# Fused attention and FFN kernel: interleaved stack rows, reordered loads, and setup work redistributed among engines and phases

### What does this kernel compute?

```python
def cond(x, cs, ...):                                   # attention A
    q, k, v = heads(x @ Wqkv.T + bqkv)                  # 16 heads of 16
    attn = softmax(q @ k.T / sqrt(HD))
    coh = sigmoid(tanh(concat(x, cs) @ Wc1.T + bc1) @ Wc2.T + bc2)
    mod = attn * coh[..., None]
    mod = mod / (mod.sum(-1, keepdims=True) + 1e-08)
    fp = layernorm(relu(cs @ We1.T + be1) @ We2.T + be2) * ln_g + ln_b   # the field
    fa = softmax(fp @ pe.T)
    mod = (1.0 - fi) * mod + fi * fa[:, None, :, None]
    return (mod @ v) @ Wout.T + bout
def attn(x, ...):                                       # attention B
    q, k, v = heads(x @ in_proj_w.T + in_proj_b)
    s = where(j > i, -inf, q @ k.T * d ** -0.5)
    return (softmax(s) @ v) @ out_proj_w.T + out_proj_b
x = x + attn(cond(x, cond_256, ...), ...)
xf = ifft(fft(quat(x), axis=1) * gate, axis=1).real
xr = hamilton(q_left_n, hamilton(xf, q_right_conj))     # linear in x
return x + ifft(fft(xr) @ w_freq, axis=-1).real + bias  # linear in x
```

### What does the change do?

Rows of a slot are no longer 16 neighbouring partitions but every sixth partition (slot, slot+6, ...), in Q and K alike. K's parts are copied ahead of Q's, each on its own wait. The field's loads come ahead of the first stack, and the late loads ahead of the second half of batch 1's stack. The copies of w2v, w2qk, FA, UT and NT from PSUM go from VectorE to ScalarE, with a semaphore of their own. The products for w2qk move from the start into step -1, where the field's first product comes ahead of the small bias products; the first spectral product and the rotation coefficients move from step 0 to the end of step -1, and the projections of batch 2 go later in step 0. Semaphore counts follow and are mostly left out here.

```diff
@@ stack (SyncE), and alike in stack_low (GpSimd)
-                    sp.wait_ge((high, mid)[part][n], 2 * (b + 1))
                     if part == 0:
                         at_least(sp, t_mm[n], SCORES[n] * (b - 1))
-                    for _, slot, name in (move for move in STACK if move[0] == part):
-                        sp.dma_start(att[name][slot_of][slot * HD:(slot + 1) * HD, :, :],
-                                     att["part"][b % len(att["part"])][:, "QK".index(name), part, :]
-                                     ).then_inc(stacked[n][slot_of], 16)
+                    for c, name in enumerate("KQ"):
+                        sp.wait_ge((high, mid)[part][n], 2 * b + c + 1)
+                        for _, slot, _ in (move for move in STACK if move[0] == part and move[2] == name):
+                            sp.dma_start(att[name][slot_of][slot:SHIFT:SLOTS, :, :],
+                                         att["part"][b % len(att["part"])][:, "QK".index(name), part, :]
+                                         ).then_inc(stacked[n][slot_of], 16)
@@ SyncE's queue
             load(FIRST_LOADS)
+            load(FIELD_LOADS)
             stack("A", 0, (0, 1))
             stack("A", 1, (0,))
-            load(FIELD_LOADS)
+            load(LATE_LOADS)
             stack("A", 1, (1,))
-            load(LATE_LOADS)
@@ ScalarE
+            def spectral_out(n):
+                act.wait_ge(mm_set, 14 + n)
+                act.activation((UT, NT)[n][:].rearrange("p k e -> p (k e)"), side[n][:], ACT.Copy).then_inc(act_cp, 1)
...
             gate_exp(0)
+            act.wait_ge(mm_set, 5)
+            act.activation(w2v[:].rearrange("p k e -> p (k e)"), scoreT[0][:], ACT.Copy).then_inc(act_cp, 1)
+            for m in range(KT):
+                act.wait_ge(mm_set, 6 + m)
+                act.activation(w2qk[:, m, :], weighed[m][:], ACT.Copy).then_inc(act_cp, 1)
...
+            for n in (0, 3, 1, 2):
+                act.wait_ge(mm_set, 10 + n)
+                act.activation(FA[:, 2 * n:2 * n + 2, :].rearrange("p b s -> p (b s)"), FIELD_BANKS[n][:],
+                               ACT.Copy).then_inc(act_cp, 1)
             act.wait_ge(vconsts, 5)
             for s in STEPS:
                 for k in range(SCORE_A):
+                    if s == 0 and k in (0, 5):
+                        spectral_out(k // 5)
...
-                        stored, mids = ((2, 4), (8, 10)) if s == 0 else ((5, 8), (12, 14))
+                        stored, mids = ((7, 10), (12, 14)) if s == 0 else ((5, 8), (12, 14))
@@ VectorE
-            folded_qk()
...
                     if s == 0:
-                        if k == 1:
-                            rotations()
                         if k in (3, 5, 12, 14):
                             sum_x((3, 5, 12, 14).index(k))
                         if k in (6, 8):
                             rotation_rows((6, 8).index(k))
-                        if k == 10:
-                            spectral_out(0)
-                        if k == 15:
-                            spectral_out(1)
...
                     if k == 2 and there(s + 1):
                         store_max("A", s + 1)
+                        if s == -1:
+                            rotations()
@@ TensorE, setup_start
-                loaded("woutn", "win_qk")
-                for m in range(KT):
-                    product(weighed[m][:], [(w["woutn"][:, k, cut(m)], w["win_qk"][:, k, :])
-                                            for k in range(KT)]).then_inc(mm_set, 1)
                 gate_logits(0)
@@ TensorE, field_k: k == 0 is now the product with we2 alone; the bias products follow
+                if k == 1:
+                    loaded("bout", "win_v", "win_qk")
+                    for m in range(2 * KT):
+                        product(weighed[1][:, m:m + 1], [(w["win_qk"][:, n, cut(m)], w["bout"][:, n:n + 1]) for n in range(KT)])
...
-                if k in (1, 2):
+                if k in (2, 3):
...
+                if k in (4, 5):
+                    m = k - 4
+                    if m == 1:
+                        pe.wait_ge(cp_set, 2)
+                    product(weighed[m][:], [(w["woutn"][:, n, cut(m)], w["win_qk"][:, n, :])
+                                            for n in range(KT)]).then_inc(mm_set, 1)
@@ TensorE, the order of steps
                     if s == 0:
                         if k < 4:
-                            project_a(2, k // 2, k % 2)
-                        if k in (4, 6, 7, 8):
-                            spectral(0, (4, 6, 7, 8).index(k))
-                        if k in (10, 11, 12, 14):
-                            spectral(1, (10, 11, 12, 14).index(k))
+                            spectral(1, k)
+                        if k in (6, 7):
+                            project_a(2, 0, k - 6)
+                        if k in (8, 10):
+                            project_a(2, 1, k // 2 - 4)
...
                         turn_max("A", s + 1)
+                    if s == -1 and k in (1, 2, 3, 4):
+                        spectral(0, k - 1)
```

More of the change, by code:

```diff
@@ L193, in program @@
         cp_set = sem("cp_set")
+        act_cp = sem("act_cp")
         dve_set = sem("dve_set")
@@ L280, in _ @@
             load(FIRST_LOADS)
+            load(FIELD_LOADS)
             stack("A", 0, (0, 1))
             stack("A", 1, (0,))
-            load(FIELD_LOADS)
+            load(LATE_LOADS)
             stack("A", 1, (1,))
-            load(LATE_LOADS)
             for s in STEPS:
                 if s == 1:
-                    sp.wait_ge(cp_set, 20)
+                    sp.wait_ge(cp_set, 11)
                     one_rows_b()
@@ L367, in stack_low @@
                     if part == 2:
-                        pool.dma_start(att[name][b % 2][slot * HD:(slot + 1) * HD, :, :],
+                        pool.dma_start(att[name][b % 2][slot:SHIFT:SLOTS, :, :],
                                        att["part"][b % len(att["part"])][:, "QK".index(name), part, :]
@@ L404, in _ @@
                     if s == 3:
-                        pool.wait_ge(cp_set, 20)
+                        pool.wait_ge(cp_set, 11)
                     residual(s - 3)
@@ L633, in _ @@
             dve.tensor_scalar(bv_sum[:], w["cols"][:, 6:8], float(S), None, ALU.mult).then_inc(vconsts, 1)
-            def folded_qk():
-                for m in range(KT):
-                    dve.wait_ge(mm_set, 3 + m)
-                    dve.tensor_copy(w2qk[:, m, :], weighed[m][:]).then_inc(cp_set, 1)
             def field_k(k):
                 if k == 1:
-                    dve.wait_ge(mm_set, 6)
+                    dve.wait_ge(mm_set, 3)
                     dve.wait_ge(ld["ln"], 16)
@@ L657, in field_k @@
                     dve.tensor_scalar(fst[:, 3:4], fst[:, 1:2], LN_EPS, None, ALU.add).then_inc(dve_set, 1)
+                    dve.wait_ge(mm_set, 4)
                     dve.wait_ge(ld["binqk"], 16)
                     dve.wait_ge(ld["binv"], 16)
-                    dve.tensor_tensor(b2qk[:], scoreT[1][:, E:E + 2 * KT], w["binqk"][:], ALU.add)
-                    dve.tensor_tensor(b2v[:], scoreT[1][:, E + 2 * KT:E + 3 * KT], w["binv"][:], ALU.add).then_inc(cp_set, 1)
+                    dve.tensor_tensor(b2qk[:], weighed[1][:, 0:2 * KT], w["binqk"][:], ALU.add)
+                    dve.tensor_tensor(b2v[:], weighed[1][:, 2 * KT:3 * KT], w["binv"][:], ALU.add).then_inc(cp_set, 1)
                 if k == 3:
-                    dve.wait_ge(mm_set, 7)
-                    dve.tensor_copy(w2v[:, :, :], scoreT[0][:]).then_inc(cp_set, 1)
-                    dve.wait_ge(cp_set, 4)
+                    dve.wait_ge(cp_set, 2)
                     for n in range(KT):
@@ L676, in field_k @@
                     dve.wait_ge(mm_set, 8)
-                    dve.tensor_copy(fpT[:].rearrange("p k b -> p (k b)"), weighed[0][:, 0:KT * NB]).then_inc(cp_set, 1)
+                    dve.tensor_copy(fpT[:].rearrange("p k b -> p (k b)"), scoreT[1][:, 0:KT * NB]).then_inc(cp_set, 1)
                 if k == 9:
@@ L687, in field_k @@
                     c.then_inc(cp_set, 1)
[L688 to L691, removed]
             def rotations():
@@ L730, in sum_x @@
                 dve.tensor_reduce(xsum[:, 2 * n:2 * n + 2, :], x[:, 2 * n:2 * n + 2], AX.X, ALU.add).then_inc(x_sum, 1)
-            def spectral_out(n):
-                dve.wait_ge(mm_set, 14 + n)
-                dve.tensor_copy((UT, NT)[n][:], side[n][:]).then_inc(cp_set, 1)
             def store_sum_v():
@@ L867, in normalise_a @@
                     dve.wait_ge(vs_sb, 1)
+                    dve.wait_ge(act_cp, 7)
                     at_least(dve, v_mm["B"], b)
@@ L998, in project_a @@
                             pe.wait_ge(m_sb["B"], b - 3)
+                        elif b == 2:
+                            pe.wait_ge(act_cp, 8)
                         else:
@@ L1006, in project_a @@
                         else:
-                            pe.wait_ge(m_sb["A"], b - 1)
```

(55 more changed lines are left out.)

### What does the profiler show before the change?

The page is one execution under the profiler, slowest core; times in us unless marked ns, Lnnn a source line. Parts: engine busy times, 40 slices in busy tenths (PEclk is TensorE's granted clock), DMA queues, the critical chain, the costliest instruction groups (busy, mean ns, idle before and its releaser), DMA issues.

```text
span 452.9 us, 7780 instructions
## 1 busy us (share of the span) xinstructions
PE 375.2 (83%) x2922; PEld 257.4 (57%) x2930; DVE 297.8 (66%) x601; ACT 220.7 (49%) x446; POOL 165.2 (36%) x254
## 2 busy tenths in 40 slices
PE   4840964999998799899989999998989898959853
PEld 3710712768666465667766766776657554636432
DVE  7220285896458756968887796878788655576550
ACT  2610000650384177487657747765845685604630
POOL 1760000230243145363626455462703444713630
PEclk9975565999999899999999999999999998996986
DMA  7699900009096596948668493938661092390010
GB/s 239 82 113 262 224 1 13 1 18 123 4 146 89 61 116 80 123 58 98 95 94 103 53 165 53 123 63 129 78 75 50 5 141 55 49 139 2 3 46 23
DMA packets 34360, 38.46 MB, mean 85 GB/s; under 512 B 6988, under 2 KB 29900, under 8 KB 34324
## 3 DMA queue, kind: packets, MB, share of 16 engines
q1 hardware_dynamic: 31268, 28.80, 45.8%
q0 software_dynamic: 3056, 9.18, 11.0%
HBM read 9.35 MB, written 2.10 MB: 25 GB/s over the span
## 4 chain that ended last, share of the span: by engine, by line
PE 58%; DVE 19%; DMA 8%; issue 5%; ACT 4%; SPq 4%; POOL 0%; ACTq 0%; DVEq 0%; POOLq 0%
PE side L987 13%; PE weighed L1194 9%; PE scoreT L1156 6%; PE side L1108 6%; PE score L1126 5%; PE side L976 5%; PE scoreT L976 4%; DMA w_bout<-bout_in 4%; DVE nmaxB L787 4%; SPq L252 3%; PE scoreT L1174 3%; PE score L1142 3%; DVE invA L839 3%; DVE nmaxA L787 2%; DMA QB<-partB 2%
## 5 line engine op out<-in xcount | busy, mean ns | idle before, releaser
L474 ACT ACTIVATE prob<-scoreT 128x512 f32<-128x512 f32 x224 | 131.0, 599 | 125.7 <-PE scoreT L1174 68.9
L787 DVE TENSOR_REDUCE nmaxA<-score 128x2 f32<-128x512 f32 x128 | 85.8, 685 | 65.7 <-PE score L1126 64.7
L787 DVE TENSOR_REDUCE nmaxB<-score 128x2 f32<-128x512 f32 (+1 forms) x96 | 65.2, 684 | 25.3 <-PE score L1142 24.3
L338 POOL TENSOR_SCALAR_AFFINE_SELECT prob<-prob 128x256 f32<-128x256 f32 (+1 forms) x96 | 45.9, 485 | 83.3 <-ACT prob L474 82.0
L1126 PE MATMUL score<-KA,QA 96*128 96x256 bf16 x256 | 51.6, 286 | 9.9 <-DVE nmaxA L787 6.4
L1156 PE MATMUL scoreT<-QA,KA 98*128 98x256 bf16 x256 | 49.3, 276 | 6.7 <-DMA QA<-shiftA 4.0
L987 PE MATMUL side<-oA,w2qk 128*128 128x256 f32 x128 | 35.3, 402 | 9.8 <-DVE oA L869 9.6
L1142 PE MATMUL score<-KB,QB 96*128 96x128 bf16 (+1 forms) x256 | 38.6, 254 | 3.0 <-DMA QB<-partB 1.9
L987 PE MATMUL side<-x,w_wqk 128*128 128x256 f32 x128 | 35.6, 413 | 6.5 <-DMA x<-xT_in 6.5
L1156 PEld LDWEIGHTS scoreT<-QA,KA 98*128 98x128 bf16 x256 | 21.9, 98 | 32.1 <-issue 14.9
L1174 PE MATMUL scoreT<-QB,KB 98*128 98x256 bf16 (+1 forms) x256 | 37.9, 253 | 2.1 <-ACT prob L474 1.7
(11 more groups left out here) (175 smaller groups left out, 608.5 us busy)
## 6 DMA issues: line engine op xcount, KB each, us to landing
KA<-partA SPq DMA_DIRECT2D x40, 128.0 KB, 7.0
QA<-partA SPq DMA_DIRECT2D x40, 128.0 KB, 7.0
KB<-partB SPq DMA_DIRECT2D x40, 128.0 KB, 5.4
QB<-partB SPq DMA_DIRECT2D x40, 128.0 KB, 5.8
x<-xT_in POOLq DMA_DIRECT2D x8, 256.0 KB, 15.4
xres<-xo_in POOLq DMA_DIRECT2D x6, 256.0 KB, 7.9
y_out_dram<-ybuf POOLq DMA_DIRECT2D x5, 256.0 KB, 6.0
QA<-partA POOLq DMA_DIRECT2D x8, 128.0 KB, 5.5
```

What stands on the lines that cost most here:

```text
L338: pool.affine_select(out=block, in_=block, compare_op=ALU.is_ge, fill=0.0, base=0, pattern=[[0, 2 if i < 4 else 4], [1, P]], channel_multi ...
L474: act.activation(prob[unit % 2][:, at:at + 2 * S], scoreT[k % 2][:], ACT.Exp, scale=SCALE).then_inc(t_exp[n], 1)
L787: dve.tensor_reduce(to, score[k % 2][:].rearrange("p (h s) -> p h s", s=cols), AX.X, ALU.max, negate=True).then_inc(s_max[n], 1)
```

### What were the times without the change?

| what | value |
|---|---|
| time, median of 3 runs | 454.4 us (452.9 to 454.89) |
| time of the profiled execution | 454.71 us |
| its span in the trace | 452.9 us |
| TensorE matmul busy | 375.2 us (83%) |
| VectorE busy | 297.8 us (66%) |
| ScalarE busy | 220.7 us (49%) |
| GpSimd busy | 165.2 us (36%) |
| mean granted TensorE clock | 0.92 of full |
| DMA moved | 38.46 MB, 34360 packets, mean 85 GB/s |

### What happened to the run time?

Change in run time: -6.1%.

The changed kernel takes 426.29 us (median of 4 runs, 424.64 to 427.99) where the kernel before took 454.21 us in the same comparison: the ratio is 0.9389, with a 95% interval of 0.9344 to 0.9434. Ratios here are formed without disturbed runs, so a ratio need not equal the quotient of two medians, and gains told with a ratio are worked out from it. The profiled execution has a span of 426.3 us, against 452.9 us before.

A forecast was written before the change was run, and what follows sets the result against it. Before step 0 no engine was taken to bind: the DMA queue held TensorE 14.0 us on bout's load. The terms 14 + 3 + 4 + 3 + 3 = 27 us led from 454.4 to about 427.5; predicted 428 us, between 417 and 441.

The forecast's parts named there:

- The wait for bout goes, 14 us: Before step 0: with the field's loads queued before the stacks, TensorE's 14.0 us wait for bout's load goes entirely.
- Batch 0's scores start earlier, 3 us: Batch 0's stack: rows over 96 partitions raise 104 GB/s if neighbouring partitions are the limit, K before Q; 3 us.
- Step -1 gets 4 us shorter: Step -1, 30 us: less idling ahead and w2v and FA copied by ScalarE take 4 us off, despite added w2qk products.
- The part that was laid to less idling: Step -1: less idling ahead of it, after a clock of 0.56; part of the 4 us, not sized alone.
- the spectral product fills the wait for the shift rows: Before step 0: the spectral product fills the wait for the shift rows, given as 1.90 us.
- Step 0 gets 3 us shorter: Step 0, 36.4 of 40 us busy: sheds one spectral product and the rotation work, perhaps 3 us shorter.
- Nothing is won in the middle: Middle steps: TensorE is busy 39.44 of 41 us, so stack copies are off the path and nothing is won.
- The tail gains 3 us: Tail: one stack copy takes 9.59 us on the chain; interleaving and the earlier K may give 3 us.
- The way to lose: Middle: interleaved rows slow copies, stacks land late, 5 us in each of six steps, near 470 us; chance of slower 0.06.

### Why was the prediction right in its sum, and where a step missed?

**The main cause** is on the DMA side. With the three DMA edits alone (interleaved rows, K copied ahead of Q, and the new queue order with the field's loads ahead of the stacks) the kernel took 429.0 us against 454.3 us. By its ratio (0.9437) that is 25.6 us, where the whole change brings 27.8 us (0.9389). Two of them attack the same wait from two sides. The new queue order alone brought 17.8 us (0.9609) and removed the 14.0 us in which TensorE waited for the 1 KB load of bout; interleaved rows alone brought 14.7 us (0.9676) and halved that wait to 7.3 us. The three edits together bring less than the 32.5 us that these two add up to, for what one has removed the other can't remove again. What K ahead of Q brings was not measured by itself.

**The wait for bout goes, 14 us: right.** In the trace of the kernel before, 14.6 us pass from the first score (30.47 us) to the field's first product (45.05 us); in the changed kernel it is 0.3 us (24.62 to 24.94 us). That the queue and not the load held it was argued from a 1 KB load that took 18.66 us to land, and with the new queue order alone it is shown: the copies still moved at 122 GB/s while batch 0's stack was in flight, and the wait was gone. The Trainium skill, DMA: Bandwidth & Descriptors, section "Queues, rings and completion order", says that each DMA engine takes a ring's descriptors in order; the trace agrees, bout landing 18.66 us after its issue behind the copies and 5.8 us with them behind it.

**Batch 0's scores start earlier, 3 us: right in kind, too small.** They start 5.9 us earlier (30.47 to 24.62 us). The rate of the copies was expected to rise if neighbouring partitions were the limit; it went from 114 to 215 GB/s while that stack was in flight. With neighbouring rows put back in the changed kernel the start is at 28.19 us, so there 3.6 of the 5.9 us go with the rows, and the other 2.3 us with everything else that the change does; interleaved rows alone, in the kernel before, brought 4.9 us.

**Step -1 gets 4 us shorter: too large, and the spectral product did not fit into its wait.** From the field's first product to step 0's first one it took 32.15 us before and 30.44 us after, 1.7 us less. The part that was laid to less idling came: with the three DMA edits alone the same stretch took 28.4 us (25.05 to 53.46 us), 3.7 us less, and the granted clock of step -1 rose from 0.56 to 0.66. The moved work then took 2.0 us back. Giving w2v and FA to ScalarE was to shorten the step, and the w2qk products, 3.4 us of TensorE's time, came into it: step -1's scores end at 49.08 us without the moved work and at 49.09 us with it, and no run shows the two apart. The step that failed is that the spectral product fills the wait for the shift rows (the copy of the scores' maxima into batch 0's stack). The prediction gave that wait as 1.90 us, which is one copy's time; TensorE waited 3.98 us. At full clock the product's four pieces of 0.87 us, 3.5 us together, would have fitted. But it ran at a granted clock of 0.57 and took 6.06 us, and step 0 began 1.9 us later for it than with the DMA edits alone. With neighbouring rows or the old queue order put back in the changed kernel the product took 4.8 us at a granted clock of 0.72 to 0.73, still more than the wait.

**Step 0 gets 3 us shorter: right, and not for the work alone.** From its first product to batch 0's projection it took 36.5 us before and 33.7 us after. TensorE has one spectral product less to do in it, 3.5 us at full clock. The clock has a part in it too: before, step 0 ran its first 2.8 us at a granted clock of 0.50, and 0.96 over the whole; after, with the spectral product run ahead of it, it is 1.00 from the start.

**Nothing is won in the middle: right.** Stack copies land in 2.5 to 3.8 us where they took 5.4 to 7.0 us, and a full step still takes 40.83 us in both traces, TensorE busy for 39.27 of them. The whole middle was 1.2 us longer in the changed kernel's trace; one step there had a granted clock of 0.92 where the same step before had 0.96, and TensorE was busy in it for 36.8 against 35.5 us. Over seven traces the middle took 270.8 to 272.0 us, so this is taken for variation and not for an effect.

**The tail gains 3 us: right, with more causes than needed.** It took 68.4 us before and 65.2 us after, since the copy of the last batch's Q (9.59 us) left the chain. Interleaved rows alone gave 65.2 us, the changed kernel with neighbouring rows put back, which keeps K first, 65.1 us, and the new queue order without either 68.5 us. So interleaved rows are enough by themselves. That K first is enough too is argued, since that kernel also holds the moved work, all of it ahead of the middle.

**The way to lose, stacks that land late in the middle because interleaved rows slow each copy, did not come about:** the rows made the copies faster. That the terms add up so well, 27 us forecast and 26.6 us measured in the spans, was in part luck, for two errors offset each other: the scores started 2.9 us earlier than thought, and step -1 gave 2.3 us less.

### What carries over to other kernels?

A small load that is waited for belongs ahead of bulk copies in its queue; look at how long it takes to land, not at its size. When DMA engines are over 90% busy at a third of the rate that other transfers of the same kernel reach, ask which partitions the destination covers before asking for fewer bytes: here the same packets took 106 and 60 ns on the mean. Work moved into a wait has to be costed at the clock granted in that wait, and two edits that remove one wait are to be tried one by one before their gains are added.

### What did the runs show of the hardware?

Copies into 16 neighbouring partitions held the DMA engines full at 114 GB/s, and copies of the same 1 KB packets into every sixth of 96 partitions at 215 GB/s, with all engines full again. The rows are the cause: interleaved in the kernel before and nothing else changed, they brought 222 GB/s while batch 0's stack was in flight, and put back on neighbouring partitions in the changed kernel 135 GB/s. The Trainium skill, SBUF — State Buffer, section "Door 1: The DMA port swizzle", says that partitions 0 to 15, which are slot 0, reach 4 of 16 ports, and gives 104 GB/s for them; the trace agrees, with 114 GB/s over a stretch that holds some other traffic. By that page's map every sixth partition from 0 to 90 reaches 13 ports, at its 27.2 GB/s for each an estimate of 354 GB/s; the trace does not reach that, with 215 GB/s. What limits the interleaved copies no run here shows. Loads in the same trace move up to 388 GB/s.

The clock of TensorE fell in the middle of work that the profile counts as busy. Windows of the changed kernel:

```profile
24.60:27.50 2.90, 2.88 (x20) 1.98 (x20) 1.92 (x5) 0.00 (x0) 2.90 (x6) 0.94 1.08 305
27.50:33.90 6.40, 6.40 (x25) 5.52 (x25) 3.05 (x12) 0.00 (x0) 2.42 (x5) 0.50 1.06 323
33.90:38.20 4.30, 4.30 (x16) 1.98 (x15) 2.28 (x5) 1.19 (x2) 0.00 (x0) 0.99 1.08 314
...
49.10:54.50 5.40, 5.40 (x13) 4.30 (x14) 1.51 (x9) 0.75 (x2) 1.08 (x2) 0.50 0.21 27
```

From 27.5 to 33.9 us TensorE is busy all the time at a granted clock of 0.50, which is the 1.2 GHz level. What it did just before and as the clock fell was the 24 bias products with one column each, which begin at 26.13 us. At 49.1 us, after a stretch in which it was busy for 3.18 of 5.80 us, the spectral product begins at the low level and runs there for 5.4 us. Busy time in the profile thus does not tell the clock; the granted clock of the stretch has to be read beside it.
